# Moving the spread of the turned keys from VectorE to GpSimd in two attentions of a four-layer decoder

## What was changed

For attentions 1 and 2 the last operation of the keys, the multiply that spreads them, is issued by GpSimd. VectorE signals the turned keys (`turned_ready`), GpSimd waits for that, multiplies and signals `spread_ready`, and TensorE waits for the latter. Attention 0, which spreads straight from PSUM, stays on VectorE. In GpSimd's order the multiply of attention 1 stands just ahead of a norm's step (`stats` 9) of another context. The two tables get entries for it, and the duration of GpSimd's causal selects in the second is set to another number.

```diff
-    ("q", 1): dict(PE=87.95, DVE=88.54), ("kv", 1): dict(PE=87.93, DVE=88.95, ACT=89.63),
+    ("q", 1): dict(PE=87.95, DVE=88.54), ("kv", 1): dict(PE=87.93, DVE=88.95, ACT=89.63, POOL=90.25),
...
-    ("out", 1): dict(PE=116.51, DVE=117.15), ("kv", 2): dict(PE=114.58, DVE=121.17, ACT=115.85),
+    ("out", 1): dict(PE=116.51, DVE=117.15), ("kv", 2): dict(PE=114.58, DVE=121.17, ACT=115.85, POOL=122.47),
...
-    ("q", 1): dict(PE=0.29, DVE=1.10), ("kv", 1): dict(PE=0.56, DVE=1.70, ACT=0.40),
+    ("q", 1): dict(PE=0.29, DVE=1.10), ("kv", 1): dict(PE=0.56, DVE=1.20, ACT=0.40, POOL=0.70),
...
-    ("ST", 1): dict(PE=0.71, ACT=2.05, POOL=4.40), ("PV", 1): dict(PE=2.08, DVE=1.35),
-    ("out", 1): dict(PE=0.42, DVE=0.30), ("kv", 2): dict(PE=0.53, DVE=1.50, ACT=0.40),
+    ("ST", 1): dict(PE=0.71, ACT=2.05, POOL=2.60), ("PV", 1): dict(PE=2.08, DVE=1.35),
+    ("out", 1): dict(PE=0.42, DVE=0.30), ("kv", 2): dict(PE=0.53, DVE=1.00, ACT=0.40, POOL=0.70),
...
-                pe.wait_ge(k_ready[c], now.nth("k_ready", a))
+                if a in (1, 2):
+                    pe.wait_ge(spread_ready[c], now.nth("spread_ready", a))
+                else:
+                    pe.wait_ge(k_ready[c], now.nth("k_ready", a))
...
+                if st[0] == "kv":
+
+                    nk = ATT[n]["nk"]
+                    pool.wait_ge(turned_ready[c], now.nth("turned_ready", n))
+                    pool.tensor_tensor(k_heads(c, n)[:, :, 0:nk], t.k_tmp[:, 0:nk].unsqueeze(1).broadcast_to([128, 4, nk]),
+                                       head8[:, :].unsqueeze(2).broadcast_to([128, 4, nk]),
+                                       ALU.mult).then_inc(spread_ready[c], 1)
+                    return
...
-                    link(dve.tensor_tensor(cosd, cosd, rot, ALU.subtract))
-                    dve.tensor_tensor(dst, *spread(cosd), ALU.mult).then_inc(k_ready[c], 1)
+                    dve.tensor_tensor(cosd, cosd, rot, ALU.subtract).then_inc(turned_ready[c], 1)
```

More of the change, by code:

```diff
@@ L200, in events_of @@
     if op == "kv" and a:
-        return [("k_read", (a, 0)), ("k_read", (a, 1)), ("k_ready", a), ("v_ready", a)]
+        ready = [("turned_ready", a), ("spread_ready", a)] if a in (1, 2) else [("k_ready", a)]
+        return [("k_read", (a, 0)), ("k_read", (a, 1)), ("v_ready", a)] + ready
     if op == "kv":
@@ L220 @@
 SIGNALS = {"PE": [],
-           "DVE": ["tok_ready", "stats_ready", "k_read", "k_ready", "q_read", "q_ready", "score_read", "nm_ready", "sum_read",
+           "DVE": ["tok_ready", "stats_ready", "k_read", "turned_ready", "k_ready", "q_read", "q_ready", "score_read", "nm_ready", "sum_read",
                    "ao_ready", "added", "hidden2_ready", "out_ready"],
            "ACT": ["feat_ready", "square_ready", "v_ready", "nmT_ready", "probs_ready", "aoT_ready", "act_hidden"],
-           "POOL": ["eps_added", "rstd_ready", "causal_ready"]}
+           "POOL": ["eps_added", "rstd_ready", "spread_ready", "causal_ready"]}
 EVENTS = [event for engine in ENGINES for event in SIGNALS[engine]]
@@ L286 @@
         "to_first": ("sin64", 0, 32), "cos32": ("cos32", 0, 32), "sin32": ("sin32", 0, 32)}
-DVE_STEPS = 50 * NC
+DVE_STEPS = 48 * NC
 def build(nc, ins, consts, out):
@@ L415, in build @@
         k_read = [sem(f"k_read{c}") for c in range(NC)]
+        turned_ready = [sem(f"turned_ready{c}") for c in range(NC)]
+        spread_ready = [sem(f"spread_ready{c}") for c in range(NC)]
         k_ready = [sem(f"k_ready{c}") for c in range(NC)]
@@ L432, in build @@
         ev = dict(feat_ready=feat_ready, tok_ready=tok_ready, stats_ready=stats_ready, square_ready=square_ready,
-                  eps_added=eps_added, rstd_ready=rstd_ready, k_read=k_read, k_ready=k_ready, v_ready=v_ready, q_read=q_read,
+                  eps_added=eps_added, rstd_ready=rstd_ready, k_read=k_read, k_ready=k_ready, turned_ready=turned_ready, spread_ready=spread_ready, v_ready=v_ready, q_read=q_read,
                   q_ready=q_ready, score_read=score_read, nm_ready=nm_ready, nmT_ready=nmT_ready,
```

## The program it belongs to

```python
q = (h @ sa_wq + sa_bq).reshape(Bx, Lx, H, HD) * scale     # attention 1; HD = 8
k = (h @ sa_wk + sa_bk).reshape(Bx, Lx, H, HD)
v = (h @ sa_wv + sa_bv).reshape(Bx, Lx, H, HD)
q = _apply_rope(q, cos[:Lx], sin[:Lx])
k = _apply_rope(k, cos[:Lx], sin[:Lx])
a = _attn(q, k, v, causal=True).reshape(Bx, Lx, E)
x = x + (a @ sa_wo + sa_bo)
h = _ln(x, ln2_g, ln2_b)
...                                                        # attention 2: the same, k and v from the context y
```

## Baseline

| | |
|---|---|
| median of 3 runs | 4993.22 us (4990.73 to 4996.95) |
| the profiled execution's own time | 5005.25 us |
| its span in the trace | 5003.5 us |
| TensorE matmuls busy | 4366.4 us (87%) |
| VectorE busy | 3556.1 us (71%) |
| ScalarE busy | 1865.3 us (37%) |
| GpSimd busy | 675.4 us (13%) |
| mean granted TensorE clock | 0.954 |

### Profiler output for the unedited kernel

The page is one execution under the profiler, slowest core; times in us unless marked ns, Lnnn a source line. Parts: engine busy times, 40 slices in busy tenths (PEclk is TensorE's granted clock), DMA queues, the critical chain, the costliest instruction groups (busy, mean ns, idle before and its releaser), DMA issues.

```text
span 5003.5 us, 174487 instructions
## 1 busy us (share of the span) xinstructions
PE 4366.4 (87%) x65164; PEld 3546.7 (71%) x65164; DVE 3556.1 (71%) x10486; ACT 1865.3 (37%) x3782; POOL 675.4 (13%) x1681
## 2 busy tenths in 40 slices
PE   1689989898998989999898999989899898999986
PEld 1477777777777777777777777777777777777775
DVE  1367777777777777777777777777777777777773
ACT  0134333333344334334333333434334433433431
POOL 0111111111111111111111111111111111111110
PEclk7699999999999999999999999999999999999996
DMA  2000000000000000000000000000000000000000
GB/s 66 3 5 4 9 4 3 10 3 9 3 8 5 3 10 3 10 3 5 8 3 10 3 10 4 3 10 3 9 3 8 5 3 10 3 10 3 4 3 3
DMA packets 65779, 35.21 MB, mean 7 GB/s; under 512 B 35640, under 2 KB 63760, under 8 KB 64912
## 3 DMA queue, kind: packets, MB, share of 16 engines
q1 hardware_dynamic: 64912, 23.29, 2.2%
HBM read 19.07 MB, written 4.19 MB: 5 GB/s over the span
## 4 chain that ended last, share of the span: by engine, by line
issue 77%; POOL 12%; PE 6%; DVE 2%; POOLq 1%; SPq 1%; ACT 1%; PEldq 0%; DMA 0%; DVEq 0%; ACTq 0%
POOL rstd L1078 7%; POOL var L1076 3%; POOL probs L1065 2%; PE pair L738 1%; PE pair L778 1%; PE pair L871 1%; PE pair L811 1%; SPq L568 1%; POOL after_wait L1063 0%; SPq L571 0%; POOLq L1077 0%; ACT probs L982 0%; PE pair L847 0%; PE pair L907 0%; PE pair L691 0%
## 5 line engine op out<-in xcount | busy, mean ns | idle before, releaser
L1266 DVE TENSOR_REDUCE nmax<-pair 128x8 f32<-128x616 f32 (+1 forms) x768 | 687.1, 936 | 300.5 <-PE pair L738 282.6
L982 ACT ACTIVATE probs<-pair 77x1024 f32<-77x1024 f32 (+1 forms) x640 | 619.3, 1020 | 302.4 <-PE pair L788 301.6
L738 PE MATMUL pair<-kT,qT 32*128 32x77 f32 (+2 forms) x9728 | 466.4, 323 | 115.6 <-ACT probs L982 73.8
L1076 POOL TENSOR_TENSOR var<-mv,eps_cols 128x1 f32<-128x1 f32 x512 | 97.0, 190 | 3157.0 <-DVE mv L1320 3157.0
L738 PEld LDWEIGHTS pair<-kT,qT 32*128 32x128 f32 x9728 | 316.9, 191 | 239.1 <-issue 232.8
L778 PE MATMUL pair<-qT,kT 32*77 32x128 f32 (+1 forms) x10240 | 383.6, 288 | 53.2 <-DVE x L1311 44.4
L966 ACT ACTIVATE nmT<-pair 128x128 fp32r<-128x128 f32 x384 | 105.7, 275 | 812.5 <-PE pair L746 811.7
L778 PEld LDWEIGHTS pair<-qT,kT 32*77 32x77 f32 (+1 forms) x10240 | 312.5, 167 | 126.4 <-issue 97.6
L1078 POOL TENSOR_TENSOR rstd<-var,minus_half 128x1 f32<-128x1 f32 x704 | 387.7, 551 | 55.2
L811 PE MATMUL pair<-probs,v 77*32 77x128 f32 (+1 forms) x6144 | 348.6, 289 | 35.0 <-ACT probs L982 27.6
L1311 DVE TENSOR_TENSOR x<-pair,x 128x128 f32<-128x128 f32 x576 | 165.2, 287 | 295.4 <-PE pair L871 295.3
(11 more groups left out here) (190 smaller groups left out, 8994.5 us busy)
## 6 DMA issues: line engine op xcount, KB each, us to landing
x_in<-in_x SPq DMA_DIRECT2D x64, 64.0 KB
out<-y SPq DMA_DIRECT2D x64, 64.0 KB, 1.6
c_in<-in_ctx SPq DMA_DIRECT2D x64, 38.5 KB
mask_in<-in_mask_Bx1xSxS_ff SPq DMA_DIRECT2D x64, 38.5 KB
keys_in<-in_mask_Bx1x1xS_if SPq DMA_DIRECT2D x64, 38.5 KB
key_in<-in_mask_Bx1x1xS_if SPq DMA_DIRECT2D x64, 0.3 KB
W<-in_L_xattn_w_qkv SPq DMA_DIRECT2D x1, 768.0 KB
Wo<-in_L_xattn_Wo SPq DMA_DIRECT2D x1, 512.0 KB
```

Source lines behind the costliest of these rows:

```text
L738: mm = pe.matmul(dst, qT, kT, start=not bs and s == 0, stop=s == halves - 1, skip_group_check=True)
L982: act.activation(t.probs[0:nk, 1024 * u:1024 * u + 1024], both_banks(c, name)[0:nk, :], ACT.Exp, bias=t.key_bias[0:nk, :] if a == 0 else 0 ...
L1076: pool.tensor_tensor(of_norm(t.var, n), src, small[eps], ALU.add).then_inc(eps_added[c], 1)
L1266: dve.tensor_reduce(t.nmax[:, 8 * u:8 * u + 8].rearrange("p (j h) -> p j h", j=2), src, AX.X, ALU.max, negate=True).then_inc(score_read[c], 1)
```

## Timing with the edit

The kernel needs nearly the same time, 0.16% less.

The changed kernel takes 4985.55 us (median of 16 runs, 4974.27 to 4992.76) against 4991.06 us (16 runs) for the kernel before in the same comparisons. The ratio is 0.9984, with a 95% interval of 0.9976 to 0.9991: about 8 us less, between 4 and 12 (the two medians alone differ by 5.5 us). The forecast was 5004 us and a small loss. The profiled execution took 4988.2 us with a span of 4986.4 us; the one of before, at 5005.25 us, was longer than all timed runs of its kernel, so the 17 us between the two pages overstate the change.

A forecast was written before the change was run, and what follows sets the result against it. TensorE was taken to bound the kernel; later scores against a saved wait gave -0.31 to +0.12 us per batch element, times 64: -20 to +8 us, put at +11 us. Forecast 5004 us, range 4974 to 5026 us.

The forecast's parts named there:

- The cost of the multiply: Attention 1's key spread on GpSimd: 0.64 us or, held likelier, 1.09 us; bias product undelayed or 0.43 us later.
- the term for what VectorE's earlier work gives back: After attention 1's keys: VectorE 0.62 us earlier at the other context's statistics, so TensorE's 0.31 us wait for them goes.
- the balance, up to +0.12 us: Attention 1's scores delay against the saved wait: -0.31 to +0.12 us per batch element, times 64: -20 to +8 us.
- the upper bound, +8 us: Upper end of attention 1's net over 64 batch elements, -20 to +8 us; the forecast went slightly over it, +11 us.
- The rival that it named: Attention 1: multiply about 0.64 us, TensorE on time, 0.31 us saved each time, 4973 us; faster by over 0.2% given 0.26.
- Attention 2: Its moved multiply: only 0.48 us less on VectorE, no such TensorE wait in the trace, so counted as nothing.

## Looking back

### Why the prediction was wrong

**The main cause.** The forecast put the move at a small loss; the kernel got about 8 us faster. The gain comes from attention 1, and the runs that move its multiply alone show two reasons: TensorE's clock falls less often at one place of the loop, which the forecast left out, and what the earlier work of VectorE gives back goes further than the forecast followed it. With attention 1's multiply alone on GpSimd the kernel took 4975.07 us against 4991.33, 16.3 us less; with extra matmuls of TensorE that removed these falls from both kernels, the same move was worth 4.0 us (4998.87 against 5002.91). So for that move about 12 of the 16 us go with the falls, and 4 us with the waits.

The falls come some 15 us after the keys of attention 1 are turned. There TensorE comes through a stretch with waits of 0.70, 0.28 and 1.10 to 1.43 us, and in 13 of 36 batch elements of the kernel before its granted clock then fell to 0.50 (1.2 GHz); the same matmuls took 2.79 instead of 1.95 us, and the batch element 73.5 instead of about 71.9 us. The changed kernel had 10 such falls, the one with attention 1's multiply alone on GpSimd 7. The Trainium skill ("TensorE: Matmul & The Clock Gate", "What's actually happening") has the clock at one of these two levels by how busy TensorE has just been; the traces agree, 0.50 or 1.00 in the rows, with the falls gone once the stretch was filled.

**What TensorE's idle time did.** The move made the wait for the keys 0.40 us longer and a later one, for a residual sum of VectorE, 0.18 us shorter (0.70 to 0.52 us in the usual case; 44.4 to 33.6 us in all). The first lies 14 us ahead of the falls, the second 5 us. That the shorter wait is what makes them rarer is inferred; no run changed it alone. Nor does the same idle time always lead to a fall: two batch elements with 0.70, 0.28 and 1.38 us of waits had one fall and none.

**The cost of the multiply was right.** The forecast held 1.09 us for likelier than 0.64, and a start of the scores 0.43 us later. Measured: 1.04 us and 0.40 us; TensorE's wait for the keys went from 60.4 to 85.9 us.

**The step that failed** is the term for what VectorE's earlier work gives back, and that the sum ended with it. The forecast took 0.31 us, TensorE's wait for the next norm's transpose, from one batch element and multiplied the balance, up to +0.12 us, by 64. That wait is 0.31 us only in the first batch element of each turn and 0.15 us in the other three. In the changed kernel the transpose starts at the same time as before in the first and 0.17 us later in the others, 0.13 us on average: that this agrees with the +0.12 us is luck. But the balance does not stay there. VectorE is 0.73 us earlier (the forecast had 0.62), and at TensorE's next wait for it, for the residual sum, TensorE is 0.17 us ahead of before in the first and 0.02 us or less in the others. Over 64 batch elements that is an estimated 3.3 us to the good, where the sum had up to 8 us of loss; it agrees with the 4.0 us that attention 1's move was worth with the falls gone. To the upper bound, +8 us, the forecast then added 3 us without a reason.

The sum also had no term for the clock. The page before showed the possibility (a mean granted clock of 0.954), and the forecast read no stretch for it. The rival that it named, the 0.31 us saved each time with a multiply of 0.64 us, isn't what happened either: the multiply was long and the kernel still got faster.

**Attention 2 was rightly given nothing.** With its multiply alone on GpSimd the kernel took 4990.40 us against 4991.33, ratio 0.9997 [0.9988, 1.0006].

**What stays open.** How the 8 us of the whole change divide between waits and falls is not shown: it was not run with TensorE filled. The counts of the falls are of one trace per kernel, and the trace of the kernel before is of an execution longer than all its timed runs, so that its 13 may be more than usual; two other traces with attention 1's multiply still on VectorE have 12. The mean granted clock recorded with each run does not show fewer falls for the whole change: over the runs with a mean above 0.962 it is 0.9653 for the kernel before (20 runs) and 0.9653 for the changed one (12), and 0.9667 with attention 1's multiply alone moved (4). Five falls fewer, 8 us, should raise it by about 0.0016 (an estimate, 8 of 4990 us); but these means hold the start of the kernel too, and in its first 430 us alone the five traces with such a mean have between 72 and 99 us at half clock.

The changed table of durations also moves 216 of 336 tiles to other PSUM banks. Alone that did nothing (0.9999 [0.9990, 1.0008]); with both multiplies moved and the banks as before the ratio was 0.9972 [0.9962, 0.9983] against 0.9984 [0.9976, 0.9991] for the change as it is. Whether the banks cost the change some 6 us can't be told from these intervals. Nor is it shown why the whole change (4985.55 us) gains less than attention 1's move alone (4975.07 us, 0.9965 [0.9953, 0.9977]).

### What to carry to other kernels

Before an operation is moved to a second engine, sum the waits of the engine that bounds the kernel not only where the operation was, but up to the next places at which it meets the relieved engine, and read each wait in every kind of loop body before it is multiplied: here it was 0.31 us in one of four and 0.15 us in the rest. Read the granted clock stretch by stretch too, and look whether the lengths of equal loop bodies come in two kinds: a change that costs or saves tenths of a us in waits can change how often the clock falls, at 1.6 us each. And when both engines work on SBUF at once, time the moved operation beside the work it will run with.

### What the runs showed of the hardware

GpSimd's multiply of 128x512 took 1.04 us while VectorE worked on residual sums and statistics, and 1.54 us while VectorE did a multiply of two SBUF tiles for 0.69 us of it; VectorE's own stayed at 0.692 us. The Trainium skill ("GPSIMD Engine Reference", "Specifications") says that GpSimd shares its SBUF interfaces with VectorE and that VectorE's instructions with two SBUF inputs contend; this trace agrees and gives the size, 0.50 us, all on GpSimd's side.

The falls of the clock follow idle pieces of 0.70, 0.28 and 1.10 to 1.43 us with work between them, and the same pieces led to a fall in one batch element and to none in another. In the trace of the kernel before, 10 of the 12 second batch elements of a turn, where the last piece is the longest, had a fall, three of the 12 fourth ones and none of the 12 first.
